# Loading each chunk of the first pass as two halves of 64 rows, one from SyncE's queue and one from GpSimd's

## The chip, the cores and the metric

The kernel runs on one core of a Trainium2 chip. The metric is the device time of one execution in microseconds (us). Three runs of the kernel before took 1855.97, 1857.75 and 1858.23 us, so the median is 1857.75 us.

## What is computed

The input `x` is 16 x 64 x 256 x 256 in float32, 268 MB. Each image is normalised in 32 groups of two channels (mean and variance over 131072 values), quantised to integers in -127..127 with one scale for the whole tensor, multiplied by a ternary 64 x 64 weight (a 1x1 convolution), and added to `x`:

```python
x + _L0_conv_ref(_gn(x), L0_conv_weight)

def _gn(v, G=32, eps=1e-5):
    g = v.reshape(B_, G, C_ // G, H_, W_)
    m = jnp.mean(g, axis=(2, 3, 4), keepdims=True)
    s = jnp.var(g, axis=(2, 3, 4), keepdims=True)
    return ((g - m) / jnp.sqrt(s + eps)).reshape(v.shape)

# in _L0_conv_ref
s = jnp.maximum(jnp.max(jnp.abs(xc)), EPS) / QMAX      # one scale for all of x
x_int = jnp.clip(jnp.round(xc / s), -QMAX, QMAX)
```

The scale needs the largest normalised value of all images, so all of `x` has to be read before the first output value can be made. It doesn't fit on the chip, so it is read twice.

## The kernel before

The tensor is cut into 128 chunks of 128 rows x 4096 columns in float32 (2 MB, 16 KB a row). The first image (8 chunks) is loaded in another layout, and 6 of its chunks stay in the memory for the second pass. `ring` holds 12 chunks: 6 slots through which the first pass turns, and the 6 kept chunks.

The first pass is about the other 120 chunks, numbered g = 0 to 119. Twelve stand unrolled (PRE) and the rest runs as nine turns of twelve (TURN) in a hardware loop. For each chunk:

- SyncE (`load1`, lines 227 to 237) waits until the chunk that used the slot six chunks earlier has had its maxima taken (semaphore `maxed`), and issues one load of 2 MB, which raises `grouped` of the slot by 16.
- GpSimd (`fold`, lines 286 to 299) waits for `grouped`, and in three additions adds the columns 1024 to 2559 to the columns 2560 to 4095, 512 at a time, into `folded`. It may overwrite a piece only when TensorE has used the one of the chunk before.
- TensorE (`part`, lines 630 to 641) waits for `grouped` too, and sums the first 1024 columns and the three folded pieces over the rows of each group with a matrix of -1/n; the result adds up in one PSUM bank.
- ScalarE (`close`, `squares`, lines 312 to 323) sums that bank to the negative mean and then squares the 4096 columns about it in place, with their sum.
- VectorE (`maxima`, lines 490 to 494) takes the largest square of each row and raises `maxed`, which frees the slot.

Once in each turn ScalarE and VectorE do the same for 3072 columns of the kept chunks (lines 341 and 503). Each engine runs its own program in order, and its waits are written out by hand; there is no scheduler.

The second pass loads the chunks again on SyncE's queue (`load2`), quantises on ScalarE and VectorE, multiplies on TensorE, adds on VectorE and stores on ScalarE's queue. GpSimd has nothing to do there and issues no transfer in the whole kernel.

The constants here: KEPT = 6, REST = 2 (chunks of the first image in slots of the ring), RING1 = 6, PRE = 12, TURN = 12, TURNS = 9, PIECES = 3. Chunk g has the place i = REST + g in the ring's order, and its slot is `slot1(i)`.

Of the kernel before, what the change touches and what calls it, by code (L numbers as in the profile page):

```python
# [12 lines left out]
P = 128  # L13
COLS = 4096
HALF = COLS // 2
KEPT = 6
RING1 = 6
RING2 = 8
SLOTS = RING1 + KEPT
TURN = 12  # L20
PRE = 12
# [13 lines left out]
def preact_quant_conv_kernel(nc: bass.Bass, x: bass.AP, weight: bass.AP, out: bass.AP):  # L35
# [10 lines left out]
    TC = C * PIX // (P * COLS)  # L46
    CHUNKS = TILES * TC
    N1 = CHUNKS - TC
    REST = TC - KEPT
    USES = REST + N1  # L50
    TURNS = (N1 - PRE) // TURN
    SHIFT = (-(USES - RING1)) % RING1
    KEPT_PARTS = KEPT * COLS // PIECE
    SOON = N1 + 1 - TURN
# [12 lines left out]
    x_chunks = flat.rearrange("(k p f) -> k p f", p=P, f=COLS)  # L67
# [4 lines left out]
    with ExitStack() as ctx:  # L72
# [3 lines left out]
        def sem(name):  # L76
            return ctx.enter_context(nc.semaphore(name))

        ring = sb("ring", [P, SLOTS, COLS])
# [4 lines left out]

        levels = sb("levels", [P, 2, HALF], I16)
        ints = levels[:, :, :].bitcast(BF16)
# [35 lines left out]
        def small(cols):  # L122
            taken[0] += cols
            assert taken[0] <= HALF
            return shared[:, taken[0] - cols:taken[0]]
# [10 lines left out]

        product = ctx.enter_context(nc.psum_tensor("product", [P, 2, HALF], F32))
        banks = product[:, :, :].rearrange("p h (b n) -> p (h b) n", n=BANK)
# [3 lines left out]
        pair_junk = product[:, 1, :]  # L142
        kept_squares = product[:, :, :].rearrange("p h f -> p (h f)")[:, 2 * HALF - PIECE:2 * HALF]
        var_ps = banks[:, 2, 0:N1 + 1]
# [17 lines left out]
        kept_maxed = sem("kept_maxed")  # L162
        first_merged = sem("first_merged")
        grouped = [sem(f"grouped{s}") for s in range(RING1)]
        x_folded = sem("x_folded")
        piece_summed = sem("piece_summed")
        part_made = sem("part_made")
# [2 lines left out]
        maxed = sem("maxed")  # L170
# [24 lines left out]
        def slot1(i):  # L195
            return (i + SHIFT) % RING1

        def loads1(i, t):
            first = [k for k in range(RING1) if slot1(k) == slot1(i)][0]
            return t * (16 * TURN // RING1) + 16 * ((i - first) // RING1 + 1)  # L200

        def slot2(t, c):
            if isinstance(t, int) and t * TC + c < EARLY:
# [4 lines left out]
        def at_quarter(q):  # L210
            return slice(q % 2 * (HALF // 2), (q % 2 + 1) * (HALF // 2))

# [7 lines left out]
        @block.sync  # L220
        def _(sp):
            for c in range(KEPT):
                sp.dma_start(ring[:, RING1 + c, :], x_rows[0, c]).then_inc(kept_loaded[c], 16)  # L223
            for i in range(REST):
                sp.dma_start(ring[:, slot1(i), :], x_rows[0, KEPT + i]).then_inc(grouped[slot1(i)], 16)

            def load1(g, t):
                i = REST + g
                if i >= RING1:
                    sp.wait_ge(maxed, t * TURN + (i - RING1 + 1))  # L230
                sp.dma_start(ring[:, slot1(i), :], x_chunks[t * TURN + (TC + g)]).then_inc(grouped[slot1(i)], 16)

            for g in range(PRE):
                load1(g, 0)
            with sp.Fori(0, TURNS) as t:
                for g in range(PRE, PRE + TURN):
                    load1(g, t)

            def load2(t, c):
                s = slot2(t, c)  # L240
                m = t * TC + c
                if isinstance(t, int) and m < SLOTS:
                    sp.wait_ge(maxed, USES - SLOTS + m + 1)
                elif isinstance(t, int) and m < EARLY:
                    sp.wait_ge(kept_stored[m - SLOTS], 32 if m - SLOTS < HALVED else 16)
                else:
                    sp.wait_ge(stored[s], 16 * (uses2(t, c) - 1))
                sp.dma_start(ring[:, s, :], x_rows[t, c]).then_inc(loaded[s], 16)

            for c in range(KEPT, TC):  # L250
                load2(0, c)
            for c in range(TC):
                load2(1, c)
            with sp.Fori(2, TILES) as t:
                for c in range(TC):
                    load2(t, c)
            for c in range(KEPT):
                sp.wait_ge(kept_stored[c], 32 if c < HALVED else 16)
            for s in range(RING1 + EARLY - SLOTS):
                last = max(m for m in range(KEPT, CHUNKS) if slot2(m // TC, m % TC) == s)  # L260
                sp.wait_ge(stored[s], 16 * uses2(last // TC, last % TC))

        @block.gpsimd
        def _(pool):
            pool.memset(own_chunk[:, :], 1.0).then_inc(filled, 1)
            pool.memset(in_block1, 1.0).then_inc(filled, 1)
            pool.memset(in_block2, 1.0).then_inc(filled, 1)
            pool.memset(heads1, 0.0).then_inc(filled, 1)
            pool.memset(ident[:, :], 0.0).then_inc(filled, 1)
            pool.memset(ident_bf, 0.0).then_inc(filled, 1)  # L270
            pool.memset(eps[:, :], GN_EPS).then_inc(filled, 1)
            pool.wait_ge(filled, 7)

            for m, width, n in ((ident[:, :], 1, P), (ident_bf, 1, P), (heads1, BLOCK1, P // BLOCK1)):
                pool.affine_select(out=m, in_=m, compare_op=ALU.not_equal, fill=1.0, base=0,
                                   pattern=[[-width, n]], channel_multiplier=1).then_inc(ident_ready, 1)
            tables = [(own_chunk[:, :], OWN), (in_block1, BLOCK1), (in_block2, BLOCK2)]
            for table, width in tables:
                pool.affine_select(out=table, in_=table, compare_op=ALU.is_ge, fill=0.0, base=0,
                                   pattern=[[-width, P // width]], channel_multiplier=1).then_inc(masked, 1)  # L280
            pool.wait_ge(masked, 3)
            for table, width in tables:
                pool.affine_select(out=table, in_=table, compare_op=ALU.is_ge, fill=0.0, base=width - 1,
                                   pattern=[[width, P // width]], channel_multiplier=-1).then_inc(masks_ready, 1)

            def fold(g, t):
                i = REST + g
                chunk = ring[:, slot1(i), :]
                pool.wait_ge(grouped[slot1(i)], loads1(i, t))
                for n in range(PIECES):  # L290
                    if isinstance(t, int) and t == 0 and g == 0:
                        pool.wait_ge(first_summed, 1)
                    elif n + 1 < PIECES:
                        pool.wait_ge(piece_summed, t * (TURN * (PIECES - 1)) + ((g - 1) * (PIECES - 1) + n + 1))
                    else:
                        pool.wait_ge(part_made, t * TURN + g)
                    a = PLAIN + n * BANK
                    pool.tensor_tensor(folded[n], chunk[:, a:a + BANK], chunk[:, a + FOLD:a + FOLD + BANK],  # L298
                                       ALU.add).then_inc(x_folded, 1)

            for g in range(PRE):
                fold(g, 0)
            with pool.Fori(0, TURNS) as t:
                for g in range(PRE, PRE + TURN):
                    fold(g, t)

        @block.scalar
        def _(act):
# [78 lines left out]
            def store_half(c, h):  # L387
                act.wait_ge(combined, 2 * (h + 1) if c == 0 else EXTRA + 2 * c + (h + 1))
                act.dma_start(out_rows[0, c][:, h * HALF:(h + 1) * HALF],
                              halves[:, 2 * slot2(0, c) + h, :]).then_inc(kept_stored[c], 16)  # L390
# [234 lines left out]
        def _(pe):  # L625
# [4 lines left out]
            def part(g, t):  # L630
                i = REST + g
                if not (isinstance(t, int) and t == 0 and g < 2):
                    pe.wait_ge(mean_kept, t * TURN + (g - 1))
                pe.wait_ge(grouped[slot1(i)], loads1(i, t))
                for n in range(PLAIN // BANK):
                    pe.matmul(parts_ps[g % 2], neg_mean1[:, :], ring[:, slot1(i), n * BANK:(n + 1) * BANK],  # L636
                              start=(n == 0), stop=False)
                for n in range(PIECES):
                    pe.wait_ge(x_folded, t * (TURN * PIECES) + (g * PIECES + n + 1))
                    pe.matmul(parts_ps[g % 2], neg_mean1[:, :], folded[n], start=False,  # L640
                              stop=(n + 1 == PIECES)).then_inc(piece_summed if n + 1 < PIECES else part_made, 1)
# [77 lines left out]
```

## Time and profile before

| | us |
|---|---|
| median of three runs | 1857.75 |
| the profiled execution | 1858.08 |
| its span, first to last instruction | 1856.3 |
| folds of the first pass, first start to last start | 47.7 to 634.1 |
| second pass | the rest, to 1856.3 |

| busy over the span | us | share |
|---|---|---|
| TensorE | 1057.3 | 57% |
| VectorE | 1337.8 | 72% |
| ScalarE | 1096.5 | 59% |
| GpSimd | 451.3 | 24% |
| DMA, mean rate | 427 GB/s | |

PE is TensorE, DVE is VectorE, ACT is ScalarE, POOL is GpSimd and SP is SyncE; PEld is TensorE's loading of weights. SPq is SyncE's sequencer, which issues transfers. An entry such as `[1.16 <-DMA ring<-in_x_dram]` is the time that an engine stood idle before the instruction, and what ended the wait. Shares over the whole span mix two passes with different work, so each pass is read by itself. There are 16 DMA engines; their share is the mean over them of the time that their packets took (it can come out slightly above 1).

### The profile page before, as it was taken

The page shows a single profiled execution, that of the slowest core. Times are in us where ns is not written, and L with a number is a line of the kernel's source. Part 1 is how long each engine was busy: PE and PEld are TensorE (multiplying, and loading weights), DVE is VectorE, ACT ScalarE, POOL GpSimd, SP SyncE. Part 2 cuts the span into 40 slices and gives each one's busy share as a digit, 9 for nine tenths or more (in the row PEclk, how much of TensorE's full clock was granted, in tenths as well). Part 3 has the DMA queues.
Part 4 walks back from the last instruction along what each step waited for, and adds up shares of the span by engine and source line. Part 5 has one row for each costly group of instructions (what it writes and reads, how often), then busy time and mean ns, then how long its engine had stood idle before and what let it go on. Part 6 is the DMA issues. An engine that isn't in the chain of part 4 may idle for free.

```text
span 1856.3 us, 10200 instructions
## 1 busy us (share of the span) xinstructions
PE 1057.3 (57%) x2222; PEld 314.2 (17%) x2239; DVE 1337.8 (72%) x707; ACT 1096.5 (59%) x797; POOL 451.3 (24%) x380
## 2 busy tenths in 40 slices
PE   0999999999999756433343334333433343334332
PEld 0333333333333211100000000000000000000000
DVE  4899999999999999755565556655655565556554
ACT  0999999999999777534344434443444344434442
POOL 0777777777777500000000000000000000000000
PEclk9999999999999955555555555555555555555555
DMA  9999999999999999999999999999999999999998
GB/s 407 429 428 428 429 429 427 428 429 429 429 429 427 428 416 430 431 429 431 431 430 432 431 430 431 432 430 432 431 430 433 430 431 431 430 431 432 430 431 352
DMA packets 54892, 792.90 MB, mean 427 GB/s; under 512 B 6241, under 2 KB 6241, under 8 KB 6241
## 3 DMA queue, kind: packets, MB, share of 16 engines
q1 hardware_dynamic: 36000, 524.30, 66.3%
q10 hardware_dynamic: 18880, 268.48, 33.8%
q8 instruction: 4, 0.07, 0.0%
q14 instruction: 8, 0.06, 0.0%
HBM read 524.32 MB, written 268.44 MB: 427 GB/s over the span
## 4 chain that ended last, share of the span: by engine, by line
DMA 66%; DVE 16%; issue 6%; ACT 4%; POOL 3%; another core or an unknown queue 2%; PE 2%; SPq 0%; DVEq 0%; ACTq 0%; POOLq 0%
DMA out_dram<-ring 36%; DMA ring<-in_x_dram 31%; DVE square_maxs L493 6%; DVE ring L597 6%; POOL levels L298 3%; ACT levels L428 2%; PE product L640 1%; DVE first_sq_maxs L503 1%; DVE levels L591 1%; ACT ring L322 1%; ACT product L315 0%; PE product L636 0%; ACT product L341 0%; SPq L223 0%
## 5 line engine op out<-in xcount | busy, mean ns | idle before, releaser
L674 PE MATMUL product<-levels,w_lhsT 128*128 128x512 bf16 x1007 | 478.4, 626 | 705.2 <-DVE levels L591 701.9
L428 ACT ACTIVATE levels<-ring,tile_affine 128x2048 int16<-128x2048 f32 x240 | 490.2, 2087 | 586.6 <-DMA ring<-in_x_dram 573.9
L597 DVE SCALAR_TENSOR_TENSOR ring<-product,out_scale,ring 128x2048 f32<-128x2048 f32 (+1 forms) x258 | 600.2, 2327 | 0.1
L493 DVE TENSOR_REDUCE square_maxs<-ring 128x4096 f32 (+1 forms) x119 | 524.5, 4418 | 27.7 <-ACT ring L322 23.4
L298 POOL TENSOR_TENSOR levels<-ring 128x512 f32<-128x512 f32 x360 | 448.9, 1275 | 183.1 <-DMA ring<-in_x_dram 180.4
L591 DVE TENSOR_SCALAR levels<-levels 128x2048 bf16<-128x2048 int16 (+1 forms) x258 | 176.1, 683 | 439.7 <-ACT levels L428 437.6
L322 ACT ACTIVATE ring<-ring,group_stats 128x4096 f32<-128x4096 f32 x119 | 441.5, 3710 | 12.5
L640 PE MATMUL product<-levels,neg_mean 128*128 128x512 f32 x720 | 364.8, 617 | 12.2
L674 PEld LDWEIGHTS product<-levels,w_lhsT 128*128 128x128 bf16 x1024 | 110.3, 130 | 1072.5 <-DVE levels L591 818.3
L636 PE MATMUL product<-ring,neg_mean 128*128 128x512 f32 x480 | 236.7, 616 | 3.3 <-DMA ring<-in_x_dram 3.2
L640 PEld LDWEIGHTS product<-levels,neg_mean 128*128 128x128 f32 x720 | 118.7, 189 | 239.3 <-POOL levels L298 205.6
L636 PEld LDWEIGHTS product<-ring,neg_mean 128*128 128x128 f32 x480 | 82.1, 190 | 148.6 <-issue 127.9
L315 ACT ACTIVATE product<-product 128x512 f32<-128x512 f32 x120 | 69.5, 579 | 18.3 <-PE product L640 18.0
L421 ACT ACTIVATE tile_affine<-act_affine 128x2 f32 (+1 forms) x30 | 6.1, 204 | 51.4 <-DVE ring L597 51.4
L406 ACT ACTIVATE levels<-ring,act_affine 128x2048 int16<-128x2048 f32 x14 | 29.2, 2090 | 12.4 <-DVE ring L597 6.8
L335 ACT ACTIVATE ring<-ring,group_stats 128x4096 f32<-128x4096 f32 x2 | 7.4, 3700 | 42.7 <-DVE group_stats L488 42.7
L484 DVE SCALAR_TENSOR_TENSOR product<-ring 128x2048 f32<-128x2048 f32 x8 | 18.4, 2298 | 12.4 <-DMA ring<-in_x_dram 12.3
L503 DVE TENSOR_REDUCE first_sq_maxs<-product 128x3072 f32 x8 | 26.8, 3348 | 0.0
L315 ACT ACTIVATION_READ_ACCUMULATOR product<-product (+1 forms) x120 | 22.5, 188 | 0.0
L341 ACT ACTIVATE product<-ring,group_stats 128x3072 f32 x8 | 22.4, 2806 | 0.0
L322 ACT ACTIVATION_READ_ACCUMULATOR ring<-ring,group_stats (+1 forms) x119 | 22.1, 186 | 0.0
L644 PE MATMUL product<-first_sum,neg_mean 128*128 128x1 f32 x2 | 0.6, 362 | 31.8 <-DVE first_sum L486 31.8
(83 smaller groups left out, 51.9 us busy)
## 6 DMA issues: line engine op xcount, KB each, us to landing
ring<-in_x_dram SPq DMA_DIRECT2D x250, 2048.0 KB, 16.2
out_dram<-ring ACTq DMA_DIRECT2D x126, 2048.0 KB, 43.5
out_dram<-ring ACTq DMA_DIRECT2D x4, 1024.0 KB, 7.2
levels<-in_L_conv_weight_dram ACTq DMA_DIRECT2D x2, 16.0 KB, 8.9
```

The source lines that it names most:

```text
L298: pool.tensor_tensor(folded[n], chunk[:, a:a + BANK], chunk[:, a + FOLD:a + FOLD + BANK], ALU.add).then_inc(x_folded, 1)
L315: nc.scalar.activation(parts_ps[g % 2], parts_ps[g % 2], ACT.Copy, accum_out=group_stats[:, 0, bass.ds(k + 1, 1)]).then_inc(mean_kept, 1)
L322: nc.scalar.activation(chunk, chunk, ACT.Square, bias=group_stats[:, 0, bass.ds(k + 1, 1)], accum_out=square_sums[:, bass.ds(k + 1, 1)]).t ...
L406: nc.scalar.activation(levels[:, h, :], halves[:, 2 * s + h, :], ACT.Identity, bias=act_affine[:, 1, 0:1], scale=act_affine[:, 0, 0:1]).th ...
L428: nc.scalar.activation(levels[:, h, :], halves[:, 2 * s + h, :], ACT.Identity, bias=tile_affine[:, a, 1, :], scale=tile_affine[:, a, 0, :] ...
L493: nc.vector.tensor_reduce(square_maxs[:, bass.ds(k + 1, 1)], ring[:, slot1(REST + g), :], AX_X, ALU.max).then_inc(maxed, 1)
L503: nc.vector.tensor_reduce(first_sq_maxs[:, bass.ds(j + REST, 1)], kept_squares, AX_X, ALU.max).then_inc(kept_maxed, 1)
L591: nc.vector.tensor_scalar(ints[:, h, at], levels[:, h, at], QMAX, -QMAX, ALU.min, ALU.max).then_inc(clip_done, 1)
L597: nc.vector.scalar_tensor_tensor(part, product[:, h, at], out_scale[:, :], part, ALU.mult, ALU.add).then_inc(combined, 1)
L636: pe.matmul(parts_ps[g % 2], neg_mean1[:, :], ring[:, slot1(i), n * BANK:(n + 1) * BANK], start=(n == 0), stop=False)
L640: pe.matmul(parts_ps[g % 2], neg_mean1[:, :], folded[n], start=False, stop=(n + 1 == PIECES)).then_inc(piece_summed if n + 1 < PIECES else ...
L674: mm = pe.matmul(product[:, h, n * BANK:(n + 1) * BANK], w_lhsT[:, :], ints[:, h, n * BANK:(n + 1) * BANK], start=True, stop=True)
```

## The change

A chunk g of the first pass with g >= 3 is loaded by two transfers of 64 rows (1 MB each). SyncE loads the rows 0 to 63 where it loaded all 128 before, behind the same wait. GpSimd loads the rows 64 to 127 of chunk g+3 right after its three additions for chunk g, behind a wait for `maxed` with the same count as SyncE's. Each slot has a second semaphore, `lower_grouped`, for the lower half, and GpSimd's `fold` and TensorE's `part` wait for both. Chunks 0 to 2 are loaded whole as before. The lower half of chunk 3 is issued before the first fold. GpSimd's last turn is unrolled, since it has no chunk left to load after its ninth fold. The second pass and the programs of ScalarE and VectorE are as before.

```diff
+AHEAD = 3
+        lower_grouped = [sem(f"lower_grouped{s}") for s in range(RING1)]
+        def lower_loads(i, t):
+            same = [k for k in range(i % RING1, i + 1, RING1) if k - REST >= AHEAD]
+            return t * (16 * TURN // RING1) + 16 * len(same)
+
+        def wait_grouped(engine, g, t):
+            i = REST + g
+            engine.wait_ge(grouped[slot1(i)], loads1(i, t))
+            if g >= AHEAD:
+                engine.wait_ge(lower_grouped[slot1(i)], lower_loads(i, t))
...
-                sp.dma_start(ring[:, slot1(i), :], x_chunks[t * TURN + (TC + g)]).then_inc(grouped[slot1(i)], 16)
+                rows = P if g < AHEAD else P // 2
+                sp.dma_start(ring[0:rows, slot1(i), :], x_chunks[t * TURN + (TC + g)][0:rows, :]).then_inc(grouped[slot1(i)], 16)
...
             def fold(g, t):
-                pool.wait_ge(grouped[slot1(i)], loads1(i, t))
+                wait_grouped(pool, g, t)
...
+            def lower_rows(g, t):
+                i = REST + g
+                if i >= RING1:
+                    pool.wait_ge(maxed, t * TURN + (i - RING1 + 1))
+                pool.dma_start(ring[P // 2:P, slot1(i), :],
+                               x_chunks[t * TURN + (TC + g)][P // 2:P, :]).then_inc(lower_grouped[slot1(i)], 16)
+
+            for g in range(AHEAD, 2 * AHEAD):
+                if REST + g < RING1:
+                    lower_rows(g, 0)
             for g in range(PRE):
                 fold(g, 0)
-            with pool.Fori(0, TURNS) as t:
+                if REST + g + AHEAD >= RING1:
+                    lower_rows(g + AHEAD, 0)
+            with pool.Fori(0, TURNS - 1) as t:
                 for g in range(PRE, PRE + TURN):
                     fold(g, t)
+                    lower_rows(g + AHEAD, t)
+            for g in range(PRE, PRE + TURN):
+                fold(g, TURNS - 1)
+                if g + AHEAD < PRE + TURN:
+                    lower_rows(g + AHEAD, TURNS - 1)
...
             def part(g, t):
-                pe.wait_ge(grouped[slot1(i)], loads1(i, t))
+                wait_grouped(pe, g, t)
```

## Rows read from the trace of the kernel before

**Rows 1.** The page's slices: DMA's busy tenths and its rate, 40 slices of 46.4 us.
```profile
DMA  9999999999999999999999999999999999999998
GB/s 407 429 428 428 429 429 427 428 429 429 429 429 427 428 416 430 431 429 431 431 430 432 431 430 431 432 430 432 431 430 433 430 431 431 430 431 432 430 431 352
```
**Rows 2.** Busy time by window of each pass: columns as in its head line.
```profile
core 0: us, PE busy (x) PEld busy (x) DVE busy (x) ACT busy (x) POOL busy (x), PEclk, DMA share, GB/s
60.00:600.00 540.00, 527.33 (x1110) 184.13 (x1109) 513.73 (x121) 513.68 (x459) 412.18 (x332) 1.00 1.01 428
...
700.00:1750.00 1050.00, 415.94 (x875) 96.03 (x888) 644.63 (x445) 458.91 (x250) 0.00 (x0) 0.50 1.01 431
```
**Rows 3.** Timeline of the first pass, 300 to 340 us: start, us, engine, line, operation.
```profile
298.19 2.81 ACT L341 ACTIVATE product<-ring,group_stats 128x3072 f32 x1
...
302.76 3.35 DVE L503 TENSOR_REDUCE first_sq_maxs<-product 128x3072 f32 x1
...
303.31 3.73 POOL L298 TENSOR_TENSOR levels<-ring 128x512 f32<-128x512 f32 x3 [1.16 <-DMA ring<-in_x_dram]
...
306.03 31.33 DVE L493 TENSOR_REDUCE square_maxs<-ring 128x4096 f32 x7
...
308.21 3.75 POOL L298 TENSOR_TENSOR levels<-ring 128x512 f32<-128x512 f32 x3 [1.16 <-DMA ring<-in_x_dram]
...
310.90 3.71 ACT L322 ACTIVATE ring<-ring,group_stats 128x4096 f32<-128x4096 f32 x1
...
322.91 3.74 POOL L298 TENSOR_TENSOR levels<-ring 128x512 f32<-128x512 f32 x3 [1.16 <-DMA ring<-in_x_dram]
...
329.00 3.71 ACT L322 ACTIVATE ring<-ring,group_stats 128x4096 f32<-128x4096 f32 x1
```
**Rows 4.** Waits in 50 to 610 us: us in total, times, longest.
```profile
POOL levels L298 <- DMA ring<-in_x_dram: 130.1, 112, 2.3
```
**Rows 5.** The line of the fold by itself: duration ns min/median/max.
```profile
L298 POOL TENSOR_TENSOR levels<-ring x360: 1260/1275/1297, 47.7 to 634.1; 128x512 f32<-128x512 f32 x180
```
**Rows 6.** The line of SyncE's loads in the first pass: durations, and issue to landing.
```profile
L231 SPq DMA_DIRECT2D ring<-in_x_dram x120: 327/333/4233, 4.9 to 619.7; - x120
L231 SPq FUSED_REGOPS  x108: 46/46/57, 91.0 to 619.5; - x108
L231 SPq MOVE ring<-in_x_dram x108: 29/29/29, 91.1 to 619.6; - x108
...
DMA to landing us min/median/max: 11.2/14.6/48.9
```
**Rows 7.** The page's DMA issues: KB each, median us from issue to landing.
```profile
out_dram<-ring ACTq DMA_DIRECT2D x4, 1024.0 KB, 7.2
levels<-in_L_conv_weight_dram ACTq DMA_DIRECT2D x2, 16.0 KB, 8.9
```
**Rows 8.** The first folds: timeline of 38 to 80 us.
```profile
47.69 3.73 POOL L298 TENSOR_TENSOR levels<-ring 128x512 f32<-128x512 f32 x3 [44.37 <-DMA ring<-in_x_dram]
...
54.51 23.28 SPq L231 DMA_DIRECT2D ring<-in_x_dram  x6
...
62.37 3.75 POOL L298 TENSOR_TENSOR levels<-ring 128x512 f32<-128x512 f32 x3 [0.78 <-DMA ring<-in_x_dram]
...
67.26 3.74 POOL L298 TENSOR_TENSOR levels<-ring 128x512 f32<-128x512 f32 x3 [1.15 <-DMA ring<-in_x_dram]
```

## The prediction

> **What bounds the kernel now.** I read the slices first. From the second slice to the last but one the DMA engines are busy all the time and move 427 to 433 GB/s, in both passes, with one slice of 416 where the passes meet [rows 1]. So the kernel is bound by the bytes that it moves, and the windows confirm it for each pass: DMA share 1.01 at 428 GB/s in the first, 1.01 at 431 GB/s in the second [rows 2]. A chunk of 2,097,152 bytes at 428 GB/s takes 4.90 us.
>
> The timeline then tells how closely the engines of the first pass follow. Folds start at 303.31, 308.21 and, three chunks later, 322.91 us: 4.90 us apart, and each has waited 1.16 us for its load [rows 3]. Over 50 to 610 us that wait is 130.1 us in 112 times, 1.16 us each [rows 4]. GpSimd's three additions take 3.75 us. ScalarE in its densest stretch starts a chunk each (329.00 - 310.90) / 4 = 4.53 us, VectorE each 31.33 / 7 = 4.48 us [rows 3]. Once in twelve chunks come 2.81 us (with the 0.19 us that every such instruction of ScalarE adds: 3.0) and 3.35 us for the kept chunks, which is 0.25 and 0.28 us a chunk. So the periods that the parts of the pipeline could hold are: DMA 4.90, ScalarE 4.78, VectorE 4.76, GpSimd 3.75 us and whatever it is given besides. The slack is thin everywhere: 0.12 us on ScalarE, 1.15 us on GpSimd.
>
> **The change part by part.** The bytes are the same, and so is the second pass. SyncE still issues 120 loads at 0.333 us each and the register work of 0.075 us [rows 6]; of its 4.90 us a chunk that is little, it waits for `maxed` most of the time, and nothing is gained or lost there. ScalarE and VectorE are untouched.
>
> GpSimd gets 117 issues of a transfer. One stands before the first fold, where it is idle until 47.69 us [rows 8]; 116 stand between two folds (11 in the unrolled twelve, 96 in the loop, 9 in the last turn). Each costs X, in order, before the next fold may start, so GpSimd's period becomes 3.75 + X, and X is free up to 1.15 us. The trace shows no transfer issued by GpSimd. The nearest rows are SyncE's issue, 0.33 us with 0.08 us of register work, 0.41 us in all [rows 6], and GpSimd's own addition of 1.275 us [rows 5]. At the low end all is hidden. [...] The upper bound is two such additions, 2.55 us. The sum: period 3.75 + 1.33 = 5.08 us, which is 0.18 above 4.90, and over 116 chunks 21 us; one more microsecond or so for the start, below. On the profiled 1858.1 us that makes 1880 us; since that execution is 0.3 us above the median I let the difference be.
>
> [...]
>
> The wait that GpSimd gets is for the maxima of chunk g-3, after the fold of chunk g. In the densest stretch the seven maxima end from 310.5 us on, 4.48 us apart [rows 3]; the one that ends at 310.5 us is needed at the end of the fold of 308.21, at 311.96 us, so 1.5 us to spare in the worst place and some 5 us elsewhere. Queued behind it are the next fold, and behind that TensorE, ScalarE and VectorE; while it has 1.5 us to spare it costs nothing.
>
> The lead. The lower half of chunk g+3 is issued at 311.96 us and is wanted when the fold of 322.91 starts, 10.95 us later less X, so 9.6 us. A whole load lands 14.6 us (median) after its issue, 11.2 at the least [rows 6], but that is mostly standing behind three whole chunks. The nearest row of the size is 1024 KB in 7.2 us [rows 7]. I take 7.2: in time by 2.4 us. The end on the other side is 11.2, late by 1.6 us in a loop of three chunks, 0.5 us a chunk.
>
> The start. The lower half of chunk 3 now goes ahead of loads that were issued before it: 1 MB, 2.4 us at 428 GB/s, on the way to the first sums. The loads that follow are issued from 54.51 us on, while the last of the first set lands just before 62.37 us [rows 8], so 7.9 us of queued work cover a shift of 2.4 us, and folding resumes in step with the DMA. I put 1 us on it, from 0 to 3.
>
> The rate. Whether two transfers of 64 rows from two queues run at the rate of one of 128 rows is not shown. Two queues side by side do, in the second pass (431 GB/s, rows of 128) [rows 2]; and two small loads of ScalarE's queue, 16 KB each, took 8.9 us beside the bulk loads [rows 7], so the queues are served in turn and not one after the other. I take the rate as unchanged, between an improvement to 431 (0.03 us a chunk, 4 us in all) and half the rate.
>
> **The rivals.** First, hidden: X stays below 1.15 us, the DMA remains the bound, and nothing moves. The chain of waits would look as now, with a shorter wait of the folds. 1854 to 1861 us. It is also where the change does nothing of weight. For it speaks that the DMA is the bound everywhere; against it, that GpSimd's margin is about one of its own instructions.
>
> [...]
>
> Third, the lead is short. If the lower half takes as long as a whole load does now at the least, 11.2 us, three chunks take 3.75 + 1.33 + 11.2 = 16.3 us, 5.43 each, 62 us more: 1920 us. With 14.6 us it is 6.56 us, 194 us more: 2052 us.
>
> Fourth, faster: two queues hide the small gaps between transfers, and X fits. At 431 GB/s the pass gains 4 us (1854); the floor is ScalarE at 4.78 us, 14 us less: 1844 us.
>
> **How the numbers follow.** Forecast, GpSimd as the bound of the first pass, 1862 to 1930 us (X from 1.2 to 1.75): 0.34. Hidden, 1854 to 1861: 0.22. Loss of rate, 1930 to 2431: 0.28. Short lead, 1900 to 2052: 0.07. Two queues faster, 1844 to 1854: 0.09. A change under 0.2% (3.7 us) can't be told from none in this kernel. Faster takes the last case but 0.01, and 0.01 of the second: 0.09. Same: 0.19 of the hidden and 0.01 of the last, 0.20. Slower: 0.34 + 0.02 + 0.28 + 0.07 = 0.71. The likeliest case alone would have 1862 to 1930. The range has to reach to the others: from 1852, which leaves 0.05 below, to 2220, which leaves the nearly complete loss of rate, 0.14, above. X at its upper bound (period 6.30 us, 162 us more, 2020) is in it.
>
> **What the profile after would show.** GpSimd's row of folds: the wait before them, which was 1.16 us for DMA, is gone, and between folds stands a transfer issue of about 1.3 us; fold starts are 5.08 us apart. The DMA rate of the first pass falls to 413 GB/s and its share below 1. The second pass stays at 431 GB/s. If the change is hidden, the folds still wait for DMA by 1.15 less X. If the rate is lost, the folds wait longer than now, for DMA, the DMA share stays at 1 while the rate falls below 400 GB/s, and a packet takes longer. If the lead is short, the folds wait for the GpSimd queue's transfers, with the DMA share below 1 in that stretch and SyncE's halves landed long before. The prediction would be wrong if X is under 1.15 us, or if the fold starts are over 5.5 us apart.

## The result and the profile after

The changed kernel takes 2273.56 us (median of four runs, 2216.40 to 2329.39) where the kernel before takes 1857.83 us (median of four). The ratio, 1.197 with a 95% interval of 1.191 to 1.203, is that of the two quicker runs of the changed kernel (2216.40 and 2229.90 us), and the profiled run is among the two slower: 2317.22 us, span 2315.6 us. The changed kernel's runs spread by 5%, against 0.1% before, and two more runs of it took 2322.81 and 2331.62 us later. So the size is known to some 5%, and its sign is not touched by the spread. The forecast was 1880 us with a range up to 2220 us. The sign was right, the size was not, and the cause was another than the one forecast.

The page's slices of the changed kernel, to be held against [rows 1] (here a slice is 57.9 us):

```profile
POOL 1544544445454444544000000000000000000000
...
DMA  9999999999999999999999999999999999999998
GB/s 381 247 238 235 240 239 239 238 239 239 237 239 238 239 239 237 240 237 261 425 430 426 430 431 431 431 431 432 431 431 431 432 431 431 431 431 432 431 431 385
```

The DMA engines are busy all the time, as before, and still they move only 235 to 240 GB/s from the third slice to the eighteenth, where they moved 428. The first pass ends in the nineteenth slice (the last in which POOL, GpSimd, works), and behind it the rate is 425 to 432 GB/s again, but for the last slice. The windows say the same in numbers; the columns are those of [rows 2]:

```profile
60.00:600.00 540.00, 349.43 (x621) 129.14 (x620) 294.10 (x69) 293.55 (x263) 260.67 (x248) 0.89 1.01 239
600.00:1100.00 500.00, 321.50 (x574) 120.08 (x574) 265.10 (x69) 265.39 (x237) 239.08 (x225) 0.89 1.01 241
1100.00:2315.00 1215.00, 485.50 (x1032) 112.52 (x1032) 753.20 (x539) 534.04 (x295) 0.00 (x0) 0.50 1.00 429
```

A share of 1.01 at 239 GB/s means that each packet holds its engine 1.8 times as long as in [rows 2] (428 / 239). The durations of the packets in the two traces say it directly: between 100 and 600 us a packet of 16 KB takes 0.615 us (median) in the kernel before and 1.08 us in the changed one. GpSimd's timeline shows what that makes of a chunk:

```profile
302.69 3.72 POOL L312 TENSOR_TENSOR levels<-ring 128x512 f32<-128x512 f32 x3 [4.59 <-DMA ring<-in_x_dram]
...
306.37 0.55 POOL L319 DMA_DIRECT2D ring<-in_x_dram  x1
...
311.47 3.72 POOL L312 TENSOR_TENSOR levels<-ring 128x512 f32<-128x512 f32 x3 [4.56 <-DMA ring<-in_x_dram]
...
320.26 3.71 POOL L312 TENSOR_TENSOR levels<-ring 128x512 f32<-128x512 f32 x3 [4.56 <-DMA ring<-in_x_dram]
```

Folds start 8.78 us apart, against 4.90 in [rows 3], and each has waited 4.6 us for its load, against 1.16. GpSimd's new issue takes 0.55 us. Over 117 chunks 8.78 - 4.90 = 3.88 us make 454 us, and the two spans differ by 459 us. So all but some 5 us of the difference is in the DMA rate of the first pass.

The issues and the time to their landing, from the page (before: [rows 6]):

```profile
ring<-in_x_dram POOLq DMA_DIRECT2D x117, 1024.0 KB, 22.5
ring<-in_x_dram SPq DMA_DIRECT2D x117, 1024.0 KB, 34.9
```

Half a chunk now takes longer to land than a whole one took (14.6 us). Both queues are backed up: the transfers are early enough, and they are served slowly.

### The profile page after: what moved, and what is told of

The parts are those of the page before. It is cut to its first block, busy times and chain, and to the rows that moved or that the text cites. A ratio compares the mean times of both kernels' runs of the same rounds, so it can differ in the third digit from the quotient of the medians.

```text
span 2315.6 us, 10611 instructions
## 1 busy us (share of the span) xinstructions
PE 1163.1 (50%) x2239; PEld 365.0 (16%) x2239; DVE 1337.5 (58%) x707; ACT 1101.7 (48%) x797; POOL 507.4 (22%) x497
## 4 chain that ended last, share of the span: by engine, by line
DMA 80%; DVE 7%; POOL 4%; issue 3%; ACT 2%; another core or an unknown queue 2%; PE 0%; POOLq 0%; SPq 0%; DVEq 0%; ACTq 0%
DMA ring<-in_x_dram 51%; DMA out_dram<-ring 29%; DVE ring L628 5%; POOL levels L312 4%; ACT levels L459 1%; DVE levels L622 1%; DVE square_maxs L524 1%; DVE first_sq_maxs L529 0%; ACT ring L360 0%; ACT ring L366 0%; ACT ring L353 0%; SPq L236 0%; SPq L262 0%; DVE product L515 0%
## 5 line engine op out<-in xcount | busy, mean ns | idle before, releaser
L667 PE MATMUL product<-ring,neg_mean 128*128 128x512 f32 x480 | 317.6, 798 | 364.0 <-DMA ring<-in_x_dram 363.9
L671 PE MATMUL product<-levels,neg_mean 128*128 128x512 f32 x720 | 380.7, 656 | 5.3
L671 PEld LDWEIGHTS product<-levels,neg_mean 128*128 128x128 f32 x720 | 152.1, 222 | 256.1 <-issue 128.1
L667 PEld LDWEIGHTS product<-ring,neg_mean 128*128 128x128 f32 x480 | 99.1, 228 | 536.8 <-issue 504.5
L319 POOL DMA_DIRECT2D ring<-in_x_dram x117 | 64.2, 549 | 0.0
```

What stands on the lines that cost most here:

```text
L319: pool.dma_start(ring[P // 2:P, slot1(i), :], x_chunks[t * TURN + (TC + g)][P // 2:P, :]).then_inc(lower_grouped[slot1(i)], 16)
```

## The experiments

The theories: A, the loss hangs on which rows a half names, in that 64 neighbouring rows that start at row 0 or 64 are loaded slower than 64 others, most of all while one half alone is being loaded; B, GpSimd's queue, or two queues of loads, cost the rate; C, three chunks of lead are too few. D came up later: with the neighbouring rows, shorter packets lose less of the rate. Each was a guess when it was named. Unless something else is said, an edit is made to the changed kernel.

### The same two queues and sizes, cut by columns

```diff
-sp.dma_start(ring[0:rows, slot1(i), :], x_chunks[...][0:rows, :])
+sp.dma_start(ring[:, slot1(i), 0:cols], x_chunks[...][:, 0:cols])      # cols = HALF from the fourth chunk on
-pool.dma_start(ring[P // 2:P, slot1(i), :], x_chunks[...][P // 2:P, :])
+pool.dma_start(ring[:, slot1(i), HALF:COLS], x_chunks[...][:, HALF:COLS])
```

> Each chunk from the fourth on is still loaded as two transfers of 1 MB, one from SyncE's queue and one from GpSimd's three chunks ahead, but cut by columns (128 rows x 8 KB) and not by rows. [...] Theory B (GpSimd's queue, or two queues of loads side by side, cost the rate): as the changed kernel, 2216 to 2330 us at 239 GB/s. Theory C (a lead of three chunks is too short for the second transfer): DMA share below 1 in the first pass and folds waiting for GpSimd's transfer, over 1900 us.

Measured: 1866.60 us, 1.0052 times the kernel before (1.0035 to 1.0069). The window of 60 to 600 us:

```profile
60.00:600.00 540.00, 526.85 (x1092) 180.79 (x1091) 506.52 (x120) 507.94 (x453) 462.98 (x435) 1.00 1.01 422
```
and the timeline:
```profile
303.90 3.74 POOL L312 TENSOR_TENSOR levels<-ring 128x512 f32<-128x512 f32 x3 [0.71 <-DMA ring<-in_x_dram]
307.58 0.57 POOL L319 DMA_DIRECT2D ring<-in_x_dram  x1
308.88 3.73 POOL L312 TENSOR_TENSOR levels<-ring 128x512 f32<-128x512 f32 x3 [0.73 <-DMA ring<-in_x_dram]
```

B falls: the same two queues, the same count of transfers of the same size, and the rate is back but for 1.4%. The rest is 422 instead of 428 GB/s, 4.97 instead of 4.90 us a chunk: (4.97 - 4.90) x 117 = 8 us, which is the excess. The rows of a transfer are 8 KB here, so there are twice as many packets, and one takes 0.313 us (median, 100 to 600 us), 1.8% over half of the 0.615 us of one of 16 KB; that this costs the 1.4% is likely and not shown by itself.

### Even rows and odd rows

```diff
-sp.dma_start(ring[0:rows, slot1(i), :], x_chunks[...][0:rows, :])
+sp.dma_start(ring[0:P:step, slot1(i), :], x_chunks[...][0:P:step, :])   # step = 2 from the fourth chunk on
-pool.dma_start(ring[P // 2:P, slot1(i), :], x_chunks[...][P // 2:P, :])
+pool.dma_start(ring[1:P:2, slot1(i), :], x_chunks[...][1:P:2, :])
```

> As the changed kernel, but SyncE loads the 64 even rows of a chunk and GpSimd the 64 odd rows. If it is the count of 64 rows that halves the rate: as the changed kernel, 2216 to 2330 us, 240 GB/s. [...] Theory B: no change against the changed kernel.

Measured: 1857.03 us (eight runs, 1855.98 to 1857.95), 0.9994 times the kernel before (0.9984 to 1.0005). The window of 60 to 600 us:

```profile
60.00:600.00 540.00, 527.43 (x1113) 184.43 (x1112) 513.95 (x122) 514.69 (x461) 468.38 (x442) 1.00 1.01 428
```
and GpSimd's timeline:
```profile
303.60 0.56 POOL L319 DMA_DIRECT2D ring<-in_x_dram  x1
304.81 3.74 POOL L312 TENSOR_TENSOR levels<-ring 128x512 f32<-128x512 f32 x3 [0.66 <-DMA ring<-in_x_dram]
308.50 0.56 POOL L319 DMA_DIRECT2D ring<-in_x_dram  x1
309.71 3.74 POOL L312 TENSOR_TENSOR levels<-ring 128x512 f32<-128x512 f32 x3 [0.65 <-DMA ring<-in_x_dram]
```

This is the changed kernel with nothing but other rows in each half: 64 rows, 1 MB, 16 KB a packet, the same queues and the same lead. The whole loss of 416 us is gone, and a packet of 16 KB takes 0.613 us (median) again. So not the count of rows but which rows they are makes it. C falls too: the lead of three chunks is enough at full rate.

### Both halves of 64 neighbouring rows from one queue

```diff
 sp.dma_start(ring[0:rows, slot1(i), :], x_chunks[...][0:rows, :]).then_inc(grouped[slot1(i)], 16)
+if g >= AHEAD:
+    sp.dma_start(ring[P // 2:P, slot1(i), :], x_chunks[...][P // 2:P, :]).then_inc(lower_grouped[slot1(i)], 16)
...
-                    lower_rows(g + AHEAD, t)          # and every other issue of GpSimd
```

> Both halves of 64 rows of a chunk from SyncE's queue, right after each other behind the same wait; GpSimd issues nothing. Theory A: as slow as the changed kernel or slower, since one queue serves a whole half before the other: 215 to 240 GB/s in the first pass, 2216 to 2431 us. Theory B (GpSimd's queue, or two queues): 1855 to 1865 us, since both are gone. Theory C: 1855 to 1865 us, since the lower half has the lead of the upper again.

Measured: 2415.19 us (one run). The window of 60 to 600 us:

```profile
60.00:600.00 540.00, 333.38 (x556) 124.70 (x554) 263.37 (x61) 262.37 (x233) 206.44 (x167) 0.85 1.01 217
```
and the folds in the timeline:
```profile
301.55 3.73 POOL L315 TENSOR_TENSOR levels<-ring 128x512 f32<-128x512 f32 x3 [5.90 <-DMA ring<-in_x_dram]
311.18 3.72 POOL L315 TENSOR_TENSOR levels<-ring 128x512 f32<-128x512 f32 x3 [5.91 <-DMA ring<-in_x_dram]
```

217 GB/s, 9.63 us a chunk, almost exactly half of the rate. The queue serves one half after the other: the two are issued 0.7 us apart and land 4.82 us apart (median, 100 to 600 us). With GpSimd's transfers gone and the lead of a whole load, the loss is larger than in the changed kernel. The second queue is not the cause; with it the rate is a little higher, 239 against 217 GB/s.

### Even and odd rows from one queue

The edit is the last one with `[0:P:2]` and `[1:P:2]`.

> Both transfers of a chunk from SyncE's queue as in the run with the halves of 64 neighbouring rows (217 GB/s, 2415 us), but even rows and odd rows. Theory A: 428 GB/s and 1857 to 1860 us, so that the choice of rows alone is worth 557 us. If two queues were needed to reach the rate with 64 rows a transfer: under 400 GB/s, over 1900 us.

Measured: 1856.00 us (one run), folds 4.90 us apart with a wait of 1.15 us. The window of 60 to 600 us:

```profile
60.00:600.00 540.00, 527.12 (x1109) 183.20 (x1108) 513.55 (x121) 513.57 (x457) 411.93 (x331) 1.00 1.01 428
```

The choice of rows alone is worth 559 us in one queue. Two queues are not needed for the rate of 64-row transfers either.

### One half only, and the same number of rows further down

These two kernels leave the other 64 rows of a chunk unloaded in the first pass, so they measure the loads and don't compute the wanted output. ScalarE takes absolute values in place of squares, so that what stays in those rows remains finite.

```diff
 # to the kernel before
-sp.dma_start(ring[:, slot1(i), :], x_chunks[...])
+sp.dma_start(ring[0:rows, slot1(i), :], x_chunks[...][0:rows, :])       # rows = 64 from the fifth chunk on
-nc.scalar.activation(chunk, chunk, ACT.Square, ...)
+nc.scalar.activation(chunk, chunk, ACT.Abs, ...)
```

> From the fifth chunk on the first pass loads only the rows 0 to 63 of a chunk, by one transfer of 1 MB from SyncE's queue, and leaves the lower rows as they are; the square about the mean is replaced by the absolute value, so that the rows left there stay finite. Half of the bytes, the same compute. Theory A: the DMA engines are still busy all the time (share 1) at 210 to 220 GB/s, a chunk takes as long as a whole one before (4.8 to 4.9 us), 1850 to 1860 us. Without a limit for 64 rows: a chunk takes 2.4 us, the DMA share of the first pass is about 0.5, and ScalarE sets the pace at 4.78 us, 1840 to 1850 us.

```diff
 # to the one above
-[0:rows]
+[32:96]
```

> As the run that loads only the rows 0 to 63 of a chunk and takes absolute values in place of squares (208 GB/s, DMA share 1, 1876 us), with one number changed: it loads the rows 32 to 95. The same 64 neighbouring rows in number, the same packets, one queue. [...] If any 64 neighbouring rows get half the rate: as before, share 1 at 208 GB/s, 1876 us.

Measured: 1876.45 us for the rows 0 to 63, 1834.72 us for the rows 32 to 95 (one run each). The first lies 16 us outside what was expected of theory A (1850 to 1860 us); what tells the theories apart is the rate and the share. The window of 100 to 600 us of the first:

```profile
100.00:600.00 500.00, 478.18 (x988) 162.63 (x986) 459.96 (x108) 461.88 (x411) 368.73 (x297) 1.00 1.01 207
```
and the landings in that stretch:
```profile
ring<-in_x_dram SPq DMA_DIRECT2D x99, 1024.0 KB, 15.8
```

and the window of the second:

```profile
100.00:600.00 500.00, 477.54 (x1064) 198.85 (x1063) 491.25 (x122) 487.93 (x439) 396.71 (x318) 0.98 0.62 220
```
with the landings:
```profile
ring<-in_x_dram SPq DMA_DIRECT2D x105, 1024.0 KB, 5.1
```

This is the plainest proof. With the rows 0 to 63 the kernel reads half of the bytes and takes longer than with all of them: the DMA engines are busy without a pause (share 1.01) at 207 GB/s, 5.06 us for 1 MB. Move the window by 32 rows, and the engines stand idle 38% of the time, a transfer lands in 5.1 us instead of 15.8, no fold waits for a load any more, and VectorE and ScalarE, busy for 491 and 488 of the 500 us, set the pace with 4.77 us a chunk (1048576 bytes at 220 GB/s). A packet of 16 KB takes 1.28 us (median) with the rows 0 to 63 and 0.61 us with the rows 32 to 95, as in the kernel before. Both are 64 neighbouring rows. The second set lies on both sides of row 64, as the even rows and the odd rows do, which kept 428 GB/s. A share of 0.62 is more than the 0.51 that 220 of 428 GB/s would need; a tenth of the packets took 1.2 us or more, and why was not looked into.

What these runs don't tell is on which side of the transfer the limit lies, and what makes it. Row p of a chunk in DRAM always goes to row p of the slot on the chip, and every edit here moved both together; the rows 0 to 63 are also the first, unbroken megabyte of a chunk in DRAM. A load of the DRAM rows 0 to 63 into the rows 32 to 95, which would separate the two, was not run. The choice of rows as the cause of the loss doesn't hang on it.

### How many issues GpSimd can carry

```diff
 # to the kernel with even and odd rows
-pool.dma_start(ring[1:P:2, slot1(i), :], x_chunks[...][1:P:2, :])
+for q in range(4):
+    at = slice(q * (HALF // 2), (q + 1) * (HALF // 2))
+    pool.dma_start(ring[1:P:2, slot1(i), at], x_chunks[...][1:P:2, at])
```

> As the kernel with even and odd rows (1857 us, 428 GB/s, GpSimd's issue 0.56 us and a wait of 0.65 us left before each fold), but GpSimd brings its 64 odd rows by four transfers of 1024 columns each, so it issues 468 instead of 117. The bytes are the same. If GpSimd's time between folds has a limit where the prediction put it (1.15 us), four issues of 0.56 us are 2.24 us, a period of 5.99 us, 1.09 over 4.90, 126 us over 116 chunks: 1960 to 2000 us, with the DMA share of the first pass near 0.85. If issues of GpSimd are hidden whatever they take: 1857 to 1880 us (the rows of 4 KB may cost some rate).

Measured: 1977.00 us (one run). The window of 100 to 600 us:

```profile
100.00:600.00 500.00, 434.24 (x853) 140.61 (x852) 397.58 (x93) 400.94 (x356) 498.17 (x598) 1.00 0.98 358
```
and GpSimd's timeline:
```profile
302.35 3.74 POOL L312 TENSOR_TENSOR levels<-ring 128x512 f32<-128x512 f32 x3
306.04 2.16 POOL L321 DMA_DIRECT2D ring<-in_x_dram  x4
308.21 3.74 POOL L312 TENSOR_TENSOR levels<-ring 128x512 f32<-128x512 f32 x3
```

No fold waits for anything any more: GpSimd is busy 498.17 of 500 us, with 3.70 + 2.16 = 5.86 us a chunk. So the mechanism of the forecast exists, and costs (5.86 - 4.90) x 116 = 111 of the 119 us measured. The 2.16 us of the issues lengthen a chunk by 0.96 us, so 1.20 us of them are hidden: the threshold is where it was put, at 1.15 us. Only its size was wrong: an issue is 0.54 to 0.57 us. One miss: the DMA share was expected near 0.85 and is 0.98. The packets held the engines longer than with even and odd rows in one transfer each: one of 16 KB took 0.72 us on average where it took 0.61, and one of 4 KB 0.18 us, so four of them 0.70 us (100 to 600 us). So the DMA was close behind GpSimd here.

### Two chunks of lead

```diff
 # to the kernel with even and odd rows
-AHEAD = 3
+AHEAD = 2
```

> As the kernel with even and odd rows, but GpSimd issues its half two chunks ahead of the folds and not three. The lead falls from 10.95 to 6.05 us. If a half needs the 7.2 us that I took, the loop of two chunks takes 7.2 + 3.75 + 0.56 = 11.5 us, 5.75 a chunk, 1950 to 1965 us. If it needs the 9.0 us that is the shortest landing seen at three chunks: 6.65 us a chunk, 2060 us. If the lead is of no weight: 1857 us. The folds would wait for GpSimd's transfer, with the DMA share below 1.

Measured: 1988.42 us (one run), DMA share 0.92 at 346 GB/s. GpSimd's timeline:

```profile
301.46 3.72 POOL L312 TENSOR_TENSOR levels<-ring 128x512 f32<-128x512 f32 x3 [1.71 <-DMA ring<-in_x_dram]
305.14 0.56 POOL L319 DMA_DIRECT2D ring<-in_x_dram  x1
308.31 3.73 POOL L312 TENSOR_TENSOR levels<-ring 128x512 f32<-128x512 f32 x3 [2.61 <-DMA ring<-in_x_dram]
```
and the landings from 100 to 600 us:
```profile
ring<-in_x_dram POOLq DMA_DIRECT2D x83, 1024.0 KB, 8.2
```

The rival of the short lead is real one step further down. A half lands in 8.2 us (median), between the two values named, and the loop of two chunks takes 8.2 + 3.7 + about 0.1 = 12.0 us; 1048576 x 2 bytes at 346 GB/s are 6.06 us a chunk. With three chunks the half lands 10.8 us after its issue, but that is not what it needs: the DMA is the bound there, each fold waits for its load, and so the landing fills what three periods leave beside a fold, 14.7 - 3.7 = 11.0 us. The need is nearer to the 8.2 us seen here, and as an estimate from it three chunks have 2.8 us to spare.

### Whole chunks from GpSimd's queue alone

```diff
 # SyncE: only the first three chunks of the first pass
-pool.dma_start(ring[P // 2:P, slot1(i), :], x_chunks[...][P // 2:P, :])
+pool.dma_start(ring[:, slot1(i), :], x_chunks[...])
```

> GpSimd alone loads the chunks from the fourth on, whole (128 rows, 2 MB, one transfer a chunk), three chunks ahead of its folds; SyncE issues nothing in the first pass after the third chunk. Were GpSimd's queue slower than SyncE's: under 420 GB/s. Otherwise the lead decides: three chunks in flight, and issue, flight and fold fit into three periods of 4.90 us if a transfer alone needs under 10 us: 1857 to 1862 us at 428 GB/s, GpSimd's issue 0.6 to 0.7 us.

Measured: 1864.73 us (one run). The window of 100 to 600 us:

```profile
100.00:600.00 500.00, 488.55 (x1026) 169.47 (x1025) 476.00 (x113) 475.95 (x426) 434.44 (x409) 1.00 1.01 428
```

GpSimd's queue carries the full rate by itself. The issue takes 0.57 us for 128 rows, 0.56 for 64: its price hardly depends on what is issued. The 7 us more, 3 us above what was expected, lie at the ends of the pass (404 GB/s in the second slice, 372 where the passes meet); that fewer bytes are queued ahead there is the likely reason, and not shown.

### Shorter packets with the neighbouring rows

Theory D: with 64 neighbouring rows the rate hangs on the length of a packet, and shorter packets lose less. If the length doesn't matter, the rate stays at the 239 GB/s of the changed kernel.

```diff
-one transfer of [64 rows, 4096 columns] a half
+two transfers a half: [64, 2048] (8 KB packets); in the second run [64, 2 pieces of 1024] (4 KB packets)
```

> The changed kernel (64 neighbouring rows a half, two queues), with each half cut into two transfers of 2048 columns: packets of 8 KB instead of 16 KB, two issues of GpSimd (1.1 us) a chunk. [...]

> The same with packets of 4 KB (each half by two transfers of two pieces of 1024 columns a row, two issues of GpSimd). [...]

Measured: 2133.70 and 2227.27 us with 8 KB, 2098.98 and 2112.40 us with 4 KB. The windows of both profiles, 8 KB first:

```profile
100.00:600.00 500.00, 370.51 (x702) 132.06 (x701) 326.41 (x76) 330.30 (x291) 329.35 (x350) 0.93 1.02 293
```
```profile
100.00:600.00 500.00, 375.27 (x716) 133.37 (x715) 333.33 (x78) 337.71 (x299) 346.26 (x356) 0.93 1.03 299
```

The kernel with packets of 4 KB is quicker in both runs than any of the six runs with 16 KB (2216.40 to 2331.62 us). With 8 KB the two runs differ by 4%, and the slower one lies among those of 16 KB. The profiled runs have 239, 293 and 299 GB/s, but the 8 KB profile is of the quicker run: as an estimate, 93.6 us over 117 chunks put the other one at 263 GB/s. Both kernels also load each half by two transfers instead of one, which was not tested alone, so packet length is fairly compared only between 8 and 4 KB, where the profiled runs differ by 2% (293 and 299 GB/s). That two transfers a half with packets of 4 KB take some of the loss back is shown; that packet length does it, and by what law, is not.

### The changed kernel again

> The changed kernel once more. Its four runs lay between 2216 and 2329 us, a spread of 5%, where the kernel before spreads by 0.1%. [...]

Measured: 2322.81 and 2331.62 us; the profiled one has 431 GB/s in the second pass, and in the first:

```profile
60.00:600.00 540.00, 347.68 (x621) 129.73 (x620) 291.57 (x68) 292.69 (x260) 261.50 (x248) 0.89 1.01 237
```

No run near 2220 us was profiled, so it stays open where the quicker runs are quicker, and why. The spread of the first four runs (2216.40 to 2329.39 us) was not seen between these two, which lie 0.4% apart.

## Why the prediction was right or wrong

**The bound.** Right: the DMA is the bound of the first pass, with no slack of its own, so the pass paid for the lost rate in full.

**The rate.** This is the step that failed: "I take the rate as unchanged". The reasons given for it were two queues side by side in the second pass (431 GB/s) and small transfers served in turn (16 KB landed in 8.9 us beside the bulk loads). Both are true and neither is about the question. The transfers in those rows span 128 rows or are tiny, and what was new in the change and mattered was not the second queue but the 64 neighbouring rows on one side of row 64: they brought the rate to 239 GB/s, and even and odd rows in the same two queues kept 428. What happened was the case "Loss of rate, 1930 to 2431". Its upper end is an estimate of the author, half the rate, which nothing had shown: 9.80 us a chunk, 4.90 x 117 = 573 us more, 2431 us. One queue came close to it, with 9.63 us and 2415 us. The changed kernel lies below, at 2274 us in the median and 8.78 us a chunk in the profile. The case had 0.28 of the chances, and the range was cut at 2220 us, inside of its span, with 0.14 left above it and no row of the trace that put the cut there. One of the four runs, 2216.40 us, lies inside the range and three lie above it. The forecast of "slower" came out, but half of its 0.71 stood on GpSimd's issue, which cost nothing; to that extent the sign was luck.

The runs side by side: 207 GB/s for the rows 0 to 63 alone, 217 for both halves of neighbouring rows in one queue (5% over 207), 239 in two queues (15% over 207). Against that, rows on both sides of row 64: transfers of 64 even and 64 odd rows reached 428 GB/s, as much as one whole, from one queue as from two, and with the rows 32 to 95 the DMA engines stood idle for 38% of the time. Why the rows matter so is shown by none of them.

**GpSimd's issue, X.** The forecast rested on X = 1.33 us, between 0.41 and 2.55 us. No run shows the 1.33 us of the sum: in the changed kernel an issue takes GpSimd 0.55 us (median of 117). That is near the low bound, so the row of SyncE's sequencer (0.41 us) was the nearer one and GpSimd's addition (1.275 us) the wrong one; elsewhere an issue took 0.56 us for 64 rows and 0.57 us for 128. With 0.55 us the forecast's own sum gives 3.75 + 0.55 = 4.30 us, well under 4.90, and the time of the "hidden" rival; the kernel with even and odd rows is that case, at 1857 us. So the likeliest case was wrong in two ways: the term that it was built on is hidden, and the term that it set to zero was all of the loss. The slack of 1.15 us was right, as the run with four issues shows, and so was the place from which it decides.

**The waits.** The wait for the maxima of chunk g-3 cost nothing, as predicted: with even and odd rows nearly every fold waits 0.65 us for its load, which is what remains of 1.15 after the issue (97 waits, 62.9 us in all, between 60 and 600 us), and none for the maxima. The lead of three chunks was enough, as predicted; the 7.2 us taken for a half were 1.0 too few by the run with two chunks of lead (8.2), and whether the margin with three is the 2.4 us of the forecast no run shows, since each fold waits for the DMA there. **The start**, put at 1 us, doesn't show in 1857.03 against 1858.08 us.

**What the profile was to show.** "If the rate is lost, the folds wait longer than now, for DMA, the DMA share stays at 1 while the rate falls below 400 GB/s, and a packet takes longer" is what it shows. Both signs that the prediction named for being wrong came as well: X under 1.15 us (0.55), and fold starts over 5.5 us apart (8.78).

## What to carry to other kernels

A transfer is not only bytes, queue and size; it matters which rows it names (217 or 428 GB/s here, in one queue). If a load has to be split, split it by even and odd rows (nothing lost here) or by columns (8 us lost), and not at row 64: in a pass that the DMA bounds that choice alone moved the time between 1856 and 2415 us. And when a change brings a form of transfer that the trace doesn't contain, rows of other forms don't bound its rate from above or below; one run with half of the bytes would have told it. A busy share of 1 says that the engines are occupied, not that they move data (1.01 stood beside 239 GB/s and beside 428 GB/s here), so the share and the GB/s are to be read together.

## What the runs showed of the hardware that was not expected

- 1 MB into the rows 0 to 63 takes as long as 2 MB into all rows, or longer: 5.06 against 4.90 us. Into the rows 32 to 95 it lands in 5.1 us where the other took 15.8 us, the wait in its queue included.
- Two queues for the two halves reach 237 to 241 GB/s and not twice 207; with each half in two transfers of shorter packets 293 to 299, in the profiled runs.
- A transfer issued by GpSimd takes 0.53 to 0.60 us of its time (means of the runs), for 64 rows or 128, 4 KB or 16 KB a packet, and its queue alone carries 428 GB/s.
- The granted clock of TensorE in the first pass was 0.89 in the changed kernel where it had been 1.00 [rows 2]. TensorE stood idle for 2.5 to 3.8 us ahead of the matmuls of a chunk there; its matmuls on the loaded columns took 798 ns on average instead of 616. It cost nothing here, since the pass waited for the DMA anyway (share 1.01).
